# Two layers of gated cross-mixing and expert FFN on one core: order of the first loads, place of the second routing mask, places of the recurrence

## The diff under test

The first transfers are issued in another order. Two of the three outer products that VectorE made go to GpSimd. The mask of the second pair is chosen at step 5, ahead of the last two units, instead of behind the output turns at step 6. In the second layer, reciprocals, divided values, the turn of y, its addition and the layer norm behind it get other places for pairs 2 and 3, and the last pair's layer norm and logits go one step later. All arithmetic stays.

```diff
-Z_DVE = ((0, 0), (0, 1), (1, 0))
+Z_DVE = ((0, 1),)
...
-FIRST = {"stats": 2, "norm": 4, "logits": 5, "best": 6, "chosen": 6, "places": 7, "weights": 8, "gT": 8}
+FIRST = {"stats": 2, "norm": 4, "logits": 5, "best": None, "chosen": None, "places": 7, "weights": 8, "gT": 8}
 LATER = {"stats": 0, "norm": 2, "logits": 3, "best": 4, "chosen": 5, "places": 6, "weights": 7, "gT": 8}
 LAYER1 = {"stats": 0, "norm": 2, "logits": 3, "best": 4, "chosen": 4, "places": 5, "weights": 9, "gT": 6}
+LAYER1_LATE = {"norm": 3, "logits": 4, "best": 4, "chosen": 4, "places": 5, "weights": 9, "gT": 6}
...
-WKV1 = {"kT": 0, "values": 1, "scan_b": 1, "scan_a": 2, "inv0": 3, "inv1": 4, "divided": 6, "y": 6, "stats2": 6}
-
-WKV1_LAST = {"kT": 1, "values": 2, "scan_b": 2, "scan_a": 3, "inv0": 4, "inv1": 6}
-LAST_Y = (NPAIR + 2, 0)
+WKV1 = {"kT": 0, "values": 1, "scan_b": 1, "scan_a": 2, "inv0": 3, "inv1": 6, "stats2": 6}
+WKV1_LAST = {"kT": 1, "values": 2, "scan_b": 2, "scan_a": 3, "inv0": 6, "inv1": 6}
+
+Y_BEHIND = {(NPAIR + 1, 0): 2, (NPAIR + 2, 1): 3}
...
-    return FIRST if m == 0 else LATER if m < NPAIR - 1 else LAYER1
+    return FIRST if m == 0 else LATER if m < NPAIR - 1 else LAYER1 if m <= NPAIR else LAYER1_LATE
...
             x_half(0)
+            windows(0, 2, toep_in[0])
+            sp.dma_start(cr0[:, 0], ctx_rev[:, 0, 0]).then_inc(ctx_in[0], 16)
             sp.dma_start(small[:], small_d).then_inc(small_in, 16)
-            sp.dma_start(cr0[:, 0], ctx_rev[:, 0, 0]).then_inc(ctx_in[0], 16)
-            windows(0, 2, toep_in[0])
             sp.dma_start(cr0[:, 1], ctx_rev[:, 0, 1]).then_inc(ctx_in[1], 16)
...
+            z_of(0)
             rstd_q(0)
             rstd_q(1)
...
-                if (m, g) == LAST_Y:
-                    divided(NPAIR - 1)
-                if 0 < m < STEPS - 1 and g == at["stats"]:
+                if m > NPAIR and g == 0 and m - 3 < NPAIR:
+                    divided(m - 3)
+                if 0 < m <= NPAIR and g == at["stats"] or (m, g) in Y_BEHIND:
                     rstd(m + 1)
-                if 0 <= p < NPAIR - 1 and g == rec["divided"]:
+                if 0 <= p < 2 and g == rec["divided"]:
                     divided(p)
...
-                if (m, g) == LAST_Y:
-                    yT(NPAIR - 1)
+                if (m, g) in Y_BEHIND:
+                    yT(Y_BEHIND[m, g])
...
-                if q < QN and 0 <= p < NPAIR - 1 and g == QS[m + 1] - QS[m] - 1:
+                if q < QN and 0 <= p < 2 and g == QS[m + 1] - QS[m] - 1:
                     yT(p)
...
             patch(0)
-            dve.wait_ge(ctx_in[0], 16)
-            outer(dve, 0, 0, z_dve)
             dve.wait_ge(ctx_in[1], 16)
             outer(dve, 0, 1, z_dve)
             patch(1)
-            outer(dve, 1, 0, z_dve)
             stats_q(1)
...
-                    if m > 0 and g == at["stats"] and (m, g) != LAST_Y:
+                    if 0 < m <= NPAIR and g == at["stats"]:
                         stats(n)
                 act_of(q)
-                if (m, g) == LAST_Y:
-                    add_y(NPAIR - 1)
+                if (m, g) in Y_BEHIND:
+                    add_y(Y_BEHIND[m, g])
                     stats(n)
                 for i, k in enumerate(CONV_AT.get(q, ())):
+                    if q == 5 and i == 0:
+                        sigmoid(1)
+                        best(sc, TOP0, E0, route_at(1) + 2)
+                        chosen0(1)
                     unit(k)
...
-                    if p < NPAIR - 1 and g == rec["y"]:
+                    if p < 2 and g == rec["y"]:
                         add_y(p)
```

## The computation

```python
# x, ctx: (8, 128, 256); four residual steps
x = x + tanh(g_xattn[0]) * conv_mix(ctx, ctx, layernorm(x))    # 16 heads of 8; outer products k v of a
                                                               # head convolved with its taps, times q
x = x + tanh(g_ffn[0]) * moe0(layernorm(x))    # 64 experts, sigmoid scores, top 6, at most 128 rows of
                                               # an expert: positions by a running count over the mask
x = x + tanh(g_xattn[1]) * wkv(layernorm(x), ctx)    # recurrence over 128 rows, y = (aa + ..) / (bb + ..)
x = x + tanh(g_ffn[1]) * moe1(layernorm(x))    # 8 experts, softmax scores, top 2
```

## The kernel as it stood

| | |
|---|---|
| time, median of 3 runs | 353.17 us (353.14 to 353.47) |
| profiled execution, its own time | 353.46 us |
| its span | 351.4 us |
| TensorE busy (matmul) | 329.7 us, 94% |
| VectorE busy | 219.8 us, 63% |
| GpSimd busy | 222.3 us, 63% |
| ScalarE busy | 167.5 us, 48% |
| first product starts | 9.44 us |
| `places` (line 934) of the second pair starts | 84.74 us |
| granted TensorE clock from 85 to 92 us, of full speed | 0.53 |
| granted TensorE clock from 92 to 100 us | 1.00 |

### Profiler output for the unedited kernel

The page is one execution under the profiler, slowest core; times in us unless marked ns, Lnnn a source line. Parts: engine busy times, 40 slices in busy tenths (PEclk is TensorE's granted clock), DMA queues, the critical chain, the costliest instruction groups (busy, mean ns, idle before and its releaser), DMA issues.

```text
span 351.4 us, 6931 instructions
## 1 busy us (share of the span) xinstructions
PE 329.7 (94%) x2596; PEld 320.6 (91%) x2596; DVE 219.8 (63%) x441; ACT 167.5 (48%) x284; POOL 222.3 (63%) x223
## 2 busy tenths in 40 slices
PE   0999999995999999999999999998989799999996
PEld 0788789995999999999999999998989799999996
DVE  3999997567372656987588663878148733522353
ACT  2460294541256249643776449563775236332222
POOL 3698799993997366927496667987674443324210
PEclk9999999998799999999999999999999999999999
DMA  6996000217333203221246641213021122031200
GB/s 196 374 415 258 0 2 0 86 44 253 114 97 85 62 0 99 63 60 32 72 148 187 209 143 49 62 60 70 11 59 33 60 60 65 17 103 39 53 30 30
DMA packets 25712, 33.38 MB, mean 95 GB/s; under 512 B 3984, under 2 KB 22352, under 8 KB 25680
## 3 DMA queue, kind: packets, MB, share of 16 engines
q1 hardware_dynamic: 25648, 32.93, 30.1%
q10 hardware_dynamic: 32, 0.02, 0.0%
HBM read 31.57 MB, written 1.37 MB: 94 GB/s over the span
## 4 chain that ended last, share of the span: by engine, by line
PE 73%; issue 7%; DVE 7%; POOL 6%; ACT 5%; DMA 1%; SPq 0%; DVEq 0%; ACTq 0%; POOLq 0%
PE U L974 36%; PE DN L1007 21%; PE U L880 3%; PE U L882 3%; PE U L883 3%; PE M L843 3%; POOL hT_lo L575 2%; DMA tz<-in_conv_pad 1%; PE DN L880 1%; PE DN L882 1%; PE DN L883 1%; PE M L927 1%; POOL xT_lo L557 1%; ACT hT_hi L784 1%; DVE sil L1249 1%
## 5 line engine op out<-in xcount | busy, mean ns | idle before, releaser
L974 PE MATMUL U<-xT_hi,w_hi 128*128 128x256 f32 x488 | 128.2, 285 | 0.0
L974 PE MATMUL U<-xT_hi,w_lo 128*128 128x256 f32 x488 | 126.2, 281 | 0.0
L575 POOL TENSOR_TENSOR hT_lo<-av,hT_hi 128x512 fp32r<-128x512 f32 x55 | 75.4, 1371 | 61.9 <-ACT hT_hi L784 61.7
L974 PE MATMUL U<-xT_lo,w_hi 128*128 128x256 f32 x488 | 97.2, 281 | 0.0
L974 PEld LDWEIGHTS U<-xT_hi,w_hi 128*128 128x128 f32 x488 | 92.7, 190 | 0.6
L974 PEld LDWEIGHTS U<-xT_hi,w_lo 128*128 128x128 f32 x488 | 92.7, 190 | 0.2
L974 PEld LDWEIGHTS U<-xT_lo,w_hi 128*128 128x128 f32 x488 | 74.8, 189 | 0.0
L784 ACT ACTIVATE hT_hi<-av 128x512 fp32r<-128x512 f32 x60 | 37.9, 632 | 70.7 <-PE DN L1007 70.5
L1007 PE MATMUL DN<-w_hi,hT_hi 128*128 128x256 f32 (+1 forms) x248 | 65.0, 294 | 2.5 <-DVE xs L1264 2.5
L1249 DVE TENSOR_TENSOR sil<-G,U 128x512 f32<-128x512 f32 x44 | 30.0, 681 | 56.0 <-PE U L974 55.8
L1007 PE MATMUL DN<-w_lo,hT_hi 128*128 128x256 f32 (+1 forms) x248 | 62.4, 284 | 0.0
(11 more groups left out here) (145 smaller groups left out, 467.4 us busy)
## 6 DMA issues: line engine op xcount, KB each, us to landing
G<-gate_rows SPq DMA_DIRECT2D x136, 64.0 KB, 2.0
w_raw<-in_w SPq DMA_DIRECT2D x8, 800.0 KB, 14.2
w_raw<-in_w SPq DMA_DIRECT2D x10, 512.0 KB, 3.9
G<-gate_rows SPq DMA_DIRECT2D x16, 128.0 KB, 3.1
xs<-in_x SPq DMA_DIRECT2D x2, 512.0 KB, 5.5
tz<-taps_with_d SPq DMA_DIRECT2D x1, 1024.0 KB, 9.7
ct<-in_ctx_t SPq DMA_DIRECT2D x4, 256.0 KB, 4.9
out_x<-xs SPq DMA_DIRECT2D x8, 128.0 KB, 1.8
```

The source lines that it names most:

```text
L575: pool.tensor_tensor(hT_lo[:, q % 2], av[:, q % AVR], hT_hi[:, q % 2].bitcast(F32), ALU.subtract).then_inc(hT_lo_ok, 1)
L974: mm = pe.matmul(dst, w[:, col + t * step:col + t * step + P], xp[:, n % 2, t, :], start=(i == 0), stop=(i == len(parts) - 1))
```

## Measured

New time over old: 1.0145, so slower.

The changed kernel takes 358.52 us (median of 4 runs, 357.82 to 358.75), against 353.25 us for the kernel before on the same chip (353.14 to 353.47). The ratio is 1.0145 with a 95% interval of 1.0127 to 1.0163: slower by 5.3 us. The profiled execution took 357.82 us.

A forecast was written before the change was run, and what follows sets the result against it. TensorE was taken to bound the kernel, busy for 329.7 of 351.4 us. From 353.2 us, minus 0.6 (start), 0.6 (second mask) and 1.5 (recurrence) gave 350.5 us, range 347.2 to 352.7.

The forecast's parts named there:

- the mask chain: VectorE's operations choosing the second mask: begun at 72.4 us, needing some 5.2 us, ending near 77.2 to 77.6 us.
- the wait of TensorE that was put at about 3 us: At the output turns, TensorE waits for the last two units' sums instead of the second mask, about 3 us.
- The move of the mask: Second mask chosen ahead of the last two units: most of TensorE's 3.5 us wait moves, minus 0.6 us.
- The warning: Slower side: two GpSimd subtractions hold the second mask's operations, last sums 2 us later, last key turn waits 3 us; about 354.3 us.
- the hope that a shorter stop keeps it up: Granted clock after TensorE's stop for the second mask: if kept up, some 3 us more off, setting the low end.
- The recurrence: Second layer, reciprocals behind the addition to xs: waits of 2.5 us and most of 0.5 us end, minus 1.5 in all.
- the growth of 1.5 us that was counted: Key turn's wait for its normalised input, 0.5 us before, was to grow by about 1.5 as pair 2's y comes later.
- The start: Ahead of the first product: outer product of 0.61 us runs on GpSimd beside the patch of the taps, minus 0.6 us.
- the two terms besides the mask: The gains claimed at the kernel's start, minus 0.6 us, and in the second layer's recurrence, minus 1.5 us.
- the patch of the taps: VectorE's patch of the first taps, ahead of the first product: expected at the same time, since it also reads the small table.

## Looking back

### Why the prediction was wrong

Predicted were 350.5 us, 2.7 us less than before; measured were 358.52 us, 5.3 us more.

**The main cause.** The change moves the choice of the second mask ahead of the last two convolution units on VectorE. There its first operation, an addition of 1 to a 128x128 tensor of fp32 numbers, meets six GpSimd operations that follow one another without a gap (71.65 to 80.93 us). VectorE was held from 71.81 to 81.02 us: 9.21 us for an operation that takes 0.22 us alone. The two units stand behind the mask in VectorE's program, so they came late, and TensorE stood 10.5 us for their sums, where before it had stood 3.5 us for the mask. Three runs show it. With the mask alone put back the kernel took 351.00 us instead of 358.52. With the mask at its new place and only GpSimd made to wait, 0.42 and 1.55 us in all, the addition took 0.23 us, TensorE's wait fell to 1.6 us and the kernel took 349.32 us. With only the addition taken from VectorE, the hold went to the next operation of that kind (5.80 us), and the kernel took 355.63 us.

**The step that failed** is the duration of the mask chain: about 5.2 us, begun at 72.4 us and ended near 77.5 us. It took the 2.07 us of the addition, read from a place where GpSimd had one operation left, as the operation's duration there. That 2.07 us was a wait for the end of GpSimd's run, and at the new place the run had 9.1 us to go. The trace before showed it: GpSimd was busy for 10.00 of the 10 us from 70 to 80 us. The chain ended at 84.45 us instead, 7 us late, and the wait of TensorE that was put at about 3 us was 10.5 us. The move of the mask, put down as minus 0.6 us, cost 7.5 us.

**The warning was too small.** The prediction named a hold by two GpSimd subtractions as the way to the slower side, worth 2 us at this place, and about 354.3 us in all. The hold was by all six operations of the run, of which those two were only the head.

**What the new place gains.** With the waits given to GpSimd the new place is 351.00 − 349.32 = 1.7 us faster than the old one. What the place alone is worth is not shown: the old place kept its own hold of about 2 us, and no run removed it. The gain is not in TensorE's waits, as the minus 0.6 us had it. They are 1.6 + 1.5 + 0.7 = 3.8 us (for the sums, the second pair's gates and a low part from GpSimd) against 3.7 us for the mask at the old place. What differs is the clock, as the hope that a shorter stop keeps it up had it. With no stop longer than 1.6 us the granted clock was 1.00 from 70 to 120 us; with the mask put back, behind a stop of 3.7 us, it was 0.56 for 4.5 us and 0.52 for 3.0 us, which cost 4.5 × 0.44 + 3.0 × 0.48 = 3.4 us by estimate. Why the times differ by only 1.7 us is not assigned.

**The clock after the long stop.** The changed kernel, with the longer stop, pays less for it than the kernel before. Its stop is followed by 5.3 us at a mean granted clock of 0.68, that of the kernel before by 5.3 us at 0.50 and 2 us at 0.61. These are the stretches of both kernels (us, PE busy, PEld, DVE, ACT, POOL, granted clock, DMA share, GB/s), of the kernel after and then of the one before:

```profile
87.40:92.70 5.30, 5.22 (x32) 5.23 (x32) 2.12 (x4) 0.60 (x1) 0.00 (x0) 0.68 0.22 56
```

```profile
84.70:90.00 5.30, 5.26 (x26) 4.95 (x27) 1.48 (x2) 0.91 (x2) 2.43 (x2) 0.50 0.82 322
90.00:92.00 2.00, 2.00 (x13) 2.00 (x12) 0.00 (x0) 0.35 (x2) 1.92 (x4) 0.61 0.27 65
```

Lost against full clock, by estimate: 5.3 × 0.32 = 1.7 us after, 5.3 × 0.50 + 2 × 0.39 = 3.4 us before. So, against the kernel before, the move of the mask makes up 10.5 − 3.5 = 7.0 us of waits, 1.5 us of a new wait for the second pair's gates, and minus 1.7 us of clock: 6.8 us, near the 7.5 us by which the runs with and without it differ. The other 0.7 us are not assigned.

**The recurrence.** Predicted minus 1.5 us. In the second layer the traces show minus 2.0 us, and the kernel with the mask alone put back is 2.1 us faster than the one before. The waits for the addition to xs fell from 2.5 to 1.1 us, not to nothing. The wait of 0.5 us for the last pair's divided values ended, as was counted, but one of 0.6 us for those of the pair before it is new, since its turn of y was moved as well (280.9 us before, 250.9 us after). The wait for the last pair's key turn is 1.3 us, near the growth of 1.5 us that was counted; the 0.5 us read as its size before belongs to another pair, between 150 and 200 us, and stays. Unforeseen, a wait of 1.3 us for the last layer norm but one ended. These waits sum to minus 1.3 us (4.3 before, 3.0 after); the other 0.7 us are not assigned.

**The start.** Predicted minus 0.6 us, not shown. TensorE's first wait was 9.4 us before and 9.1 to 9.6 us in the six profiles with the new order of loads. Nor does a gain show later: the first addition of convolution outputs to xs began at 37.76 us before and at 37.28 to 38.49 us in those six. So the 2.1 us of the two terms besides the mask came out as predicted, 0.6 + 1.5, partly by luck. What failed in the start's term is the patch of the taps, which was expected at the same time: it began at 8.58 us instead of 8.07 us, and the first product now waits for it and not for the outer product. GpSimd's outer product, now at the start, strikes VectorE in the same way (start, us, engine, line, operation; in the changed kernel):

```profile
7.46 1.04 POOL L396 TENSOR_TENSOR z<-cr 128x512 f32<-128x512 f32 x1 [5.14 <-DMA cr<-in_ctx_rev]
7.58 0.93 DVE L1109 TENSOR_SCALAR nmax<-small 128x2 f32<-128x2 f32 x1 [0.48 <-DMA small<-in_small]
...
8.58 0.60 DVE L1104 SCALAR_TENSOR_TENSOR tz<-anti,small,tz 128x128 f32<-128x128 f32 x2
```

The operation on two elements a partition took 0.93 us instead of the 0.16 us that it took before the change, and it stands ahead of the patch of the taps. That the outer product runs beside VectorE saved 0.61 us of VectorE's work ahead of the first product; by the traces this hold, and the small table that was now waited for, gave most of it back. No run took them away.

### What to carry to other kernels

When a VectorE operation beside GpSimd shows many times the duration that it has elsewhere, read it as a wait, which here mostly ended with GpSimd's run, and before moving it look at how long GpSimd works without a gap at the new place. A gap can be made on purpose: GpSimd's waits for two short operations cost it 2 us here and made the changed kernel 9.2 us faster, 3.8 us faster than the kernel before. Which form the VectorE operation has matters too, and a second SBUF input was no escape here.

### What the runs showed of the hardware

VectorE was held not for one GpSimd operation but for the whole run of six, 9.2 us, and no boundary between them let it in. Ahead of some GpSimd operations it does get in: in the kernel before, the same addition for the first pair began at 46.70 us beside a subtraction of 45.49 to 47.39 us and ended at 47.48 us, while GpSimd went straight on to an outer product at 47.35 us. What makes that boundary different was not tried.

```profile
45.49 1.90 POOL L533 TENSOR_TENSOR w_lo<-w_raw,w_hi 128x800 fp32r<-128x800 f32 x1
...
46.70 0.78 DVE L1187 TENSOR_SCALAR sc<-es 128x128 f32<-128x128 f32 x1
47.35 2.03 POOL L395 TENSOR_TENSOR z<-cr 128x512 f32<-128x512 f32 x2
```

Held were an operation with one tensor and a constant (9.21 us), the same with two SBUF inputs (9.28 us) and a comparison from fp32 to bf16 (5.80 us). Not held beside the same run were the reciprocal (0.95 us), the maxima (0.35 us for two) and the replacements (0.21 us).

The Trainium skill, "SBUF — State Buffer", section "Who interferes with whom", says of a VectorE operation in a mode that uses both ports, against GpSimd: "Whoever issues first gets the shared pair for the whole instruction; the other **fully blocks** (not throttle)." By that section an operation with two SBUF inputs contends with a GpSimd operation that reads SBUF, `tensor_scalar` can enter such a mode, and a form with at most one SBUF input outside those modes does not contend. The forms that were held and those that were not agree with it, if the addition and the comparison ran in such a mode, which no row names. On the length they differ: by that section the addition would have been held for what was left of one GpSimd operation, an estimate of at most 1.9 us from the longest of the six, and it was held for six; the measurement decides.
